# One stage of a decoder layer on one Trainium2 core: from pairs of tiles in a loop to a written-out pipeline of single tiles

## The chip, the cores and the metric

The kernel runs on one core of a Trainium2 chip. The time is device microseconds of one execution of the whole program. A core has five engines that each run their own list of instructions in order and wait for each other through semaphores: TensorE (PE in the profile, PEld for its weight loads), VectorE (DVE), ScalarE (ACT), GpSimd (POOL) and SyncE (SP), which here issues most DMA transfers. TensorE writes to PSUM, and its clock is granted at one of two levels, 1.2 or 2.4 GHz.

## The reference

A layer in three parts (autocorrelation, attention with a state, quantised feed-forward) for x of shape 2 x 1024 x 2048, so 2048 rows, 16 tiles of 128. The stage in question takes the attention's output, writes it into the state, and reads the state for the gated MLP behind it:

```python
def rat_read(res, W, gamma, beta, num_outputs):          # 512 groups of 4 columns, 2 outputs here
    y = jnp.einsum('blhc,hoc->bloh', res.reshape(b, l, H, C), W)
    yn = (y - y.mean(-1)) * rsqrt(y.var(-1) + EPS)
    return yn * gamma + beta

def rat_write(res, y, wod_w, wab_w, wab_b, du_w, du_b):
    o_d = y @ wod_w.T;  A_B = y @ wab_w.T + wab_b
    out, delta_low = o_d[..., :H], o_d[..., H:]           # 512 and 8 columns
    delta = softplus(delta_low @ du_w.T + du_b)
    A_neg = -softplus(A_logit)                            # A_logit, B_proj, B_skip: parts of A_B
    A_bar = exp(delta * A_neg)
    B_bar = (A_bar - 1) / (A_neg - SSM_EPS) * B_proj
    B_bar_skip = delta * B_skip
    return hs * [A_bar, 1] + out * [B_bar, B_bar_skip]    # 3 of 4 columns decay, the fourth adds

hidden = rat_write(hidden, attn_out, ...)
mlp_in = rat_read(hidden, mlp_read_w, mlp_read_g, mlp_read_b, 2)
```

## The kernel before

The program is a row of stages with a barrier of all engines between them: autocorrelation (names a_), query, key and value (b_), attention (c_), the stage of this case (d_, function pass_write_read), the MLP with its own write of the state (e_, pass_mlp) and the feed-forward (f_, with ef_ for memory that both share). Between stages data goes through device memory: this stage reads attn_t (attention, transposed) and h1 (the state's rows) and writes hs1 (new state) and y2_t (normalised reads, transposed).

Per tile the stage does the following. SP loads d_ot (attention) and d_hs (state). TensorE projects d_ot into out_ps (512 columns) and ab_ps (120 columns); ScalarE copies the former to d_od (L1625), VectorE adds a bias to the latter (the ab copy, L1631). TensorE turns eight low columns of it (L1639), ScalarE copies them (L1644), TensorE multiplies them into delta_ps (L1649), and VectorE adds a bias (the delta copy, L1653). ScalarE takes absolute value, exponential and logarithm (L1681, L1683, L1689); for 48 columns the logarithm is a polynomial of eleven VectorE instructions (L1663, L1666). VectorE then computes the softplus (L1699), a coefficient (L1704 to L1708) and the decay product (L1713), whose exponential ScalarE takes (L1717). GpSimd computes the drive, `od * coef` (L1727, the drive product), two products for the skip column (L1733, L1737), and adds the skip to the state's fourth column (L1740). VectorE updates the other three columns in place: plus drive, times decay, minus drive (three state updates, L1749 to L1754 before, L1763 to L1770 after, the same instructions). The tile is stored, TensorE turns it in 16 pieces into banks d_tp, ScalarE copies them to d_xt, TensorE reads with d_wr into two banks d_rd, ScalarE copies to d_y, VectorE takes statistics and normalises (reciprocal and two instructions to d_yn), TensorE turns the result, ScalarE applies gain and shift on the copy to d_yt, and SP stores it.

The kernel before does this for pairs of tiles. A list per engine says which part of the work runs for which pair, by a lag in pair steps:

```python
steps(sp,  [(load_hs, 1), (store_state, 2), (load_o, 0), (store_y, 3)])
steps(pe,  [(write, 0), (turn_state, 2), (read, 2), (deltas, 0), (turn_y, 2)])
steps(act, [(copy_out, 0), (decay, 1), (copy_state, 2), (copy_read, 2), (copy_low, 0), (roots, 2), (soft, 0), (copy_y, 2)])
steps(dve, [(plus, 1), (copy_ab, 0), (state, 1), (statistics, 2), (spin, 0), (normalise, 2)])
```

The first four steps are written out, four more run as two rounds of a loop, the last are written out again. There are two d_tp banks, two d_rd banks, and two ab_ps banks, one per tile of a pair. TensorE and ScalarE wait at the start for all constants; SP issues seven of them before the first d_ot.

Of the kernel before, what the change touches and what calls it, by code (L numbers as in the profile page):

```python
# [1775 lines left out]
def pass_write_read(nc, sem, attn_t, h1, w_out, du, du_bias, ab_bias, read_w, gains, shifts, hs1, y2_t):  # L1776

    N_OUT = 2
    with ExitStack() as ctx:
# [39 lines left out]
        hs1_out = [sem(f"d_hs1_out{q}") for q in range(2 * PAIR)]  # L1819
        y2_out = [sem(f"d_y2_out{r}") for r in range(PAIR)]  # L1820
        spare, spare_sp = sem("d_spare"), sem("d_spare_sp")

        XT_N, YT_N = KX // 4, N_OUT * HC // 4
        TP_STEP = PAIR * (XT_N + YT_N)

        def base(step):
            return (step - 2) * TP_STEP

        def turned(step, kind, r):

            return base(step) + {"x": (r + 1) * XT_N, "y": PAIR * XT_N + (r + 1) * YT_N}[kind]

        def steps(eng, stages):


            first = 4

            def step(s, parity, static):  # L1840
                for stage, lag in stages:
                    if not static or 0 <= s - lag < PAIRS:
                        stage(s - lag, (parity + lag) % 2)

            for s in range(first):
                step(s, s % 2, True)
            with eng.Fori(0, (PAIRS - first) // 2) as i:
                for parity in range(2):
                    step(first + i * 2 + parity, parity, False)
            for s in range(PAIRS, PAIRS + max(lag for _, lag in stages)):  # L1850
                step(s, s % 2, True)

        def place(parity, r):
            return parity * PAIR + r

        def times(g, parity):

            return (g - parity) * 8

        def later(g, value):  # L1860
            return 0 if isinstance(g, int) and g == 0 else value
# [4 lines left out]
        def _(sp):  # L1866
            sp.dma_start(wo[:], w_out.rearrange("(c p) o -> p c o", p=P)).then_inc(consts_in, 16)
            sp.dma_start(wr[:], read_w).then_inc(consts_in, 16)
            sp.dma_start(gain[:], gains).then_inc(consts_in, 16)
            sp.dma_start(shift[:], shifts).then_inc(consts_in, 16)  # L1870
            w.load_consts(sp, du, du_bias, ab_bias)

            def load_o(g, parity):
# [7 lines left out]
            def load_hs(g, parity):
                for r in range(PAIR):
                    q = place(parity, r)

                    wait(sp, hs1_out[q], times(g, parity))
                    alone(sp, spare_sp)
                    if not isinstance(g, int) or g > 1:
                        sp.wait_ge(tp_filled, turned(g, "x", r))
                        alone(sp, spare_sp)
                    sp.dma_start(hs[:, q, :], h1[bass.ds(g * PAIR * P + r * P, P), :]).then_inc(hs_in[q], 16)  # L1890

            def store_state(g, parity):
                for r in range(PAIR):
                    q = place(parity, r)
                    sp.wait_ge(w.state_done, g * PAIR + r + 1)
                    sp.wait_ge(w.skip_done, g * PAIR + r + 1)
                    alone(sp, spare_sp)
                    sp.dma_start(hs1[bass.ds(g * PAIR * P + r * P, P), :], hs[:, q, :]).then_inc(hs1_out[q], 16)
# [1073 lines left out]
```

## Time and profile before

| | |
|---|---|
| median of the runs | 2899.96 us (2899.65 to 2905.58, three runs) |
| the profiled execution | 2902.07 us, its span 2900.3 us |
| busy in the span | PE 84%, PEld 54%, DVE 51%, ACT 39%, POOL 39% |
| busy from 1247 to 1655 us (408 us) | PE 255.27, PEld 172.03, DVE 284.18, ACT 215.91, POOL 177.45 us |
| granted TensorE clock there | 0.73 of full speed |

The profile is of one execution. A line of its views names the engine, the line of the code, the operation, and out<-in by the program's names; in brackets stands how long the engine sat idle before it and what ended that. Shares over the whole span average over stages with different limits, so the stage is read by itself. A TensorE clock of 1.0 is 2.4 GHz, 0.5 is 1.2 GHz.

### The profile page before, as it was taken

How to read it: one execution, taken by the hardware profiler on the slowest of the kernel's cores; microseconds unless marked ns; L12 is line 12 of the kernel's file. 1: busy time of each engine (PE TensorE's matmuls, PEld its weight loads, DVE VectorE, ACT ScalarE, POOL GpSimd, SP SyncE). 2: the span in 40 equal slices, each digit the busy share in tenths (PEclk: the TensorE clock that was granted, in tenths of full speed). 3: DMA queues.
4: the chain of work that ended last, by engine and by line, in shares of the span. 5: the costliest groups of instructions: out<-in, count | busy, mean ns of one | idle time of the engine just before them, and what ended most of it. 6: DMA issues, size and time to landing. Idle time of an engine off the chain costs nothing. (4 is left out here: it accounts for less than half of the span.)

```text
span 2900.3 us, 38272 instructions
## 1 busy us (share of the span) xinstructions
PE 2435.4 (84%) x14016; PEld 1561.6 (54%) x14016; DVE 1472.5 (51%) x2749; ACT 1142.2 (39%) x1867; POOL 1125.0 (39%) x735
## 2 busy tenths in 40 slices
PE   5999958888879999846676599999999983599997
PEld 4666636555544444413454477777777761245553
DVE  1555543333435555448777302444444447377775
ACT  1222215444314444414656402323233232567772
POOL 7646300000028787845354101122121224565651
PEclk9999988999969999967776699999999996799998
DMA  5334233121221111033433460222221229545444
GB/s 203 119 142 145 87 108 137 62 94 58 71 85 39 61 53 41 34 121 102 146 118 128 132 220 1 89 72 87 73 87 59 87 87 225 123 97 124 115 96 115
DMA packets 109924, 293.08 MB, mean 101 GB/s; under 512 B 13985, under 2 KB 63649, under 8 KB 86862
## 3 DMA queue, kind: packets, MB, share of 16 engines
q1 hardware_dynamic: 97582, 245.98, 23.7%
q0 software_dynamic: 12192, 45.09, 7.9%
q8 instruction: 95, 1.56, 0.2%
q14 instruction: 55, 0.45, 0.0%
HBM read 219.38 MB, written 92.64 MB: 108 GB/s over the span
## 5 line engine op out<-in xcount | busy, mean ns | idle before, releaser
L1727 POOL TENSOR_TENSOR e_drive<-e_od,e_coef 128x1536 f32<-128x1536 f32 x16 | 68.5, 4278 | 639.7 <-DVE e_coef L1708 639.7
L2413 DVE TENSOR_TENSOR ef_xs<-e_up_ps,e_silu 128x256 f32<-128x256 f32 x128 | 53.1, 424 | 445.7 <-issue 161.5
L2302 PE MATMUL e_out_ps<-ef_wd_xb,ef_xs 128*128 128x512 f32 x512 | 265.8, 601 | 2.5 <-DVE ef_xs L2413 2.5
L2288 PE MATMUL e_gate_ps<-ef_inv,ef_wg 128*128 128x256 f32 x1024 | 246.3, 384 | 20.3 <-DMA ef_wu<-in_mlp_up 14.8
L2296 PE MATMUL e_up_ps<-ef_inv,ef_wu 128*128 128x256 f32 x1024 | 242.3, 380 | 0.0
L1495 ACT ACTIVATE c_p<-c_s_ps 128x1024 f32<-128x1024 f32 (+1 forms) x160 | 150.2, 939 | 225.9 <-PE c_s_ps L1446 224.0
L2288 PEld LDWEIGHTS e_gate_ps<-ef_inv,ef_wg 128*128 128x128 f32 x1024 | 187.0, 191 | 52.9 <-issue 25.7
L2296 PEld LDWEIGHTS e_up_ps<-ef_inv,ef_wu 128*128 128x128 f32 x1024 | 195.0, 190 | 26.7
L1382 POOL TENSOR_TENSOR c_total<-c_total,c_p 128x1024 f32<-128x1024 f32 x96 | 200.1, 2084 | 12.8 <-ACT c_p L1495 3.8
L376 PE MATMUL a_fw<-a_xt,a_dft 128*128 128x256 f32 x768 | 172.0, 385 | 12.3 <-ACT a_sq L447 11.6
L2365 ACT ACTIVATE e_silu<-e_gate_ps 128x256 f32<-128x256 f32 x128 | 46.3, 383 | 342.4 <-PE e_gate_ps L2288 342.1
L1523 DVE CUSTOM_DVE_ANT_0 c_junk<-c_row_ps,c_mask 128x128 bf16<-128x128 f32 (+3 forms) x256 | 115.0, 488 | 113.5 <-PE c_row_ps L1418 113.4
L924 PE MATMUL b_pj<-b_wq,b_yt 128*128 128x512 f32 x384 | 171.1, 602 | 1.5 <-ACT b_yt L979 1.5
L376 PEld LDWEIGHTS a_fw<-a_xt,a_dft 128*128 128x128 f32 x768 | 147.5, 193 | 38.6 <-ACT a_sq L447 14.3
L1418 PE MATMUL c_row_ps<-c_k,c_q 32*128 32x512 f32 (+3 forms) x768 | 153.9, 533 | 14.7 <-DMA c_v<-v 14.0
L2304 PEld LDWEIGHTS e_ab_ps<-ef_wd_xb,ef_xs 128*128 128x128 f32 x480 | 91.5, 191 | 115.3 <-issue 115.3
L869 POOL DMA_DIRECT2D q_t<-b_qkt x16 | 12.3, 772 | 362.6 <-ACT b_qkt L989 362.6
L2610 POOL TENSOR_TENSOR ef_xs<-ef_wd_xb,ef_inv 128x2048 f32<-128x2048 bf16 x30 | 126.8, 4229 | 40.7 <-ACT f_q L2714 40.7
L2686 PE MATMUL f_down_ps<-ef_wd_xb,f_qit 128*128 128x512 bf16 x512 | 123.5, 392 | 12.4 <-DVE f_res L2821 10.0
L1727 POOL TENSOR_TENSOR d_drive<-d_od,d_coef 128x1536 f32<-128x1536 f32 x16 | 62.9, 3932 | 181.0 <-DVE d_coef L1708 181.0
L924 PEld LDWEIGHTS b_pj<-b_wq,b_yt 128*128 128x128 f32 x384 | 73.8, 196 | 88.1 <-issue 86.1
L979 ACT ACTIVATE b_yt<-b_tp,b_shift,b_gain 128x128 f32<-128x128 f32 x192 | 68.9, 483 | 132.8 <-PE b_tp L896 132.8
(262 smaller groups left out, 5151.3 us busy)
## 6 DMA issues: line engine op xcount, KB each, us to landing
a_xf<-in_x_twice SPq DMA_DIRECT2D x16, 1024.0 KB, 6.0
a_xl<-in_x_twice SPq DMA_DIRECT2D x16, 1024.0 KB, 8.0
h<-a_xn SPq DMA_DIRECT2D x16, 1024.0 KB, 10.5
b_x<-h SPq DMA_DIRECT2D x16, 1024.0 KB, 7.1
d_hs<-h SPq DMA_DIRECT2D x16, 1024.0 KB, 6.5
hs<-d_hs SPq DMA_DIRECT2D x16, 1024.0 KB, 7.4
e_hs<-hs SPq DMA_DIRECT2D x16, 1024.0 KB, 4.9
e_res<-h SPq DMA_DIRECT2D x16, 1024.0 KB, 4.8
```

The lines of the kernel that those rows point to most:

```text
L376: last = nc.tensor.matmul(fw[kt % 2][:, part, :], dft[:, b * CH + c, (kt % CH) * P:(kt % CH + 1) * P], xt[:, b * CH + c, :], start=(c == c ...
L924: last = nc.tensor.matmul(bank[:], yt[:, r, o * HC + c, :], wq[:, o * HC + c, :], start=(c == 0), stop=(c == HC - 1))
L1382: nc.gpsimd.tensor_tensor(total, first, p[:, r % PT, :, x0:], ALU.add).then_inc(summed, 1)
L1418: nc.tensor.matmul(row_ps[:, place[t] % BANKS, 0:width], q[rows, s, i * P:(i + 1) * P], k[rows, s, half * KEYS:half * KEYS + width], start ...
L1495: nc.scalar.activation(p[:, r % PT, :, x0:W], s_ps[:, :, x0:W], ACT.Exp).then_inc(exp_ready, 1)
L1523: nc.vector.tensor_tensor_reduce(junk[:, place[t] % 4, 0:width], rows, mask[:, KEYS - width:], 1.0, -3e38, ALU.add, ALU.max, best).then_in ...
L1727: self.nc.gpsimd.tensor_tensor(out, od, coef, ALU.mult).then_inc(self.drive_ready, 1)
L2288: last = nc.tensor.matmul(gate_ps[n % 2][:, 0:N], wg[:, c, m * P:(m + 1) * P], y[:, g % 2, c, :], start=(c == 0), stop=(c == HC - 1))
L2296: last = nc.tensor.matmul(up_ps[n % 2][:, 0:N], wu[:, c, m * P:(m + 1) * P], y[:, g % 2, HC + c, :], start=(c == 0), stop=(c == HC - 1))
L2302: nc.tensor.matmul(out_ps[t % GT][:], lhs, wo[:, m, 0:H], start=(m == 0), stop=(m == MC - 1))
L2610: nc.gpsimd.tensor_tensor(xs[:, i, :], xb[:, t % 2, :], inv[:, i, :], ALU.mult).then_inc(xs_ready, 1)
L2686: last = nc.tensor.matmul(down_ps[n % 2][:], qit[:, k, :], wd[:, k, n * 512:(n + 1) * 512], start=(k == 0), stop=(k == KF - 1))
```

## The change

The loop and the pairs go. All engines are written out over 21 steps of one tile, and step s works on up to five tiles: projection of tile s, state of tile s-1, read of tile s-2, statistics of s-3, normalising of s-4, and the copy and store of s-5 behind it. Within a step each engine's list is in an order of its own, and parts of it are split: the state updates are placed one by one around the delta copy, and the read's four banks around the delta. There are three banks d_tp instead of two, one ab_ps bank instead of two, three buffers of d_ot and d_hs instead of four, one d_xt and three d_y. The polynomial runs over 48 columns of one tile instead of 96 of two. ScalarE copies a read bank with one instruction instead of two. In TensorE's projection the 120 ab columns come ahead of the 512. On SP the projection weights and the first d_ot go out ahead of the other constants, which have semaphores of their own and are waited for where they are first used.

```diff
-        tp = [ps(f"tp{i}", [P, 4, P]) for i in range(2)]
+        tp = [ps(f"tp{i}", [P, 4, P]) for i in range(TP)]
...
-        ab_ps = [ps(f"ab_ps{r}", [P, OD - H]) for r in range(PAIR)]
+        ab_ps = ps("ab_ps", [P, OD - H])
...
+            sp.dma_start(wo[:], w_out.rearrange("(c p) o -> p c o", p=P)).then_inc(wo_in, 16)
+            load_o(0)
             w.load_consts(sp, du, du_bias, ab_bias)
+            load_hs(0)
+            load_o(1)
+            sp.dma_start(wr[:], read_w).then_inc(wr_in, 16)
+            sp.dma_start(gain[:], gains).then_inc(affine_in, 16)
+            sp.dma_start(shift[:], shifts).then_inc(affine_in, 16)
+            load_hs(1)
+            for s in range(STEPS + 1):
+                load_o(s + 2)
+                store_y(s - 5)
+                store_state(s - 1)
+                load_hs(s + 1 if s else STEPS)
...
-            steps(pe, [(write, 0), (turn_state, 2), (read, 2), (deltas, 0), (turn_y, 2)])
+            for s in range(STEPS):
+                write(s)
+                turn_state(s - 2)
+                if is_tile(s):
+                    if s == 0:
+                        pe.wait_ge(w.consts_in, 48)
+                    w.pe_turn_low(pe, s, s % 2)
+                read(s - 2, 0)
+                read(s - 2, 1)
+                if is_tile(s):
+                    w.pe_delta(pe, s)
+                read(s - 2, 2)
+                read(s - 2, 3)
+                turn_y(s - 4)
...
-                        for i in range(N_OUT):
-                            last = nc.scalar.activation(out[:, i], bank[:, :, i, :], ACT.Copy)
-                        last.then_inc(rd_emptied, 1)
+                        nc.scalar.activation(out, rd[b % 2][:], ACT.Copy).then_inc(rd_emptied, 1)
...
+            for s in range(STEPS + 1):
+                copy_y(s - 5)
+                if is_tile(s):
+                    act.wait_ge(projected, s + 1)
+                    w.act_copy_out(act, s, s % 2, out_ps[:])
+                copy_state(s - 2)
+                if is_tile(s):
+                    w.act_copy_low(act, s)
+                if is_tile(s - 1):
+                    w.act_decay(act, s - 1, 0)
+                copy_read(s - 2)
+                if is_tile(s):
+                    w.act_soft(act, s, s % 2, 0)
+                root(s - 3)
```

VectorE, the middle of the stage. Before, one pair: from the second tile's decay product (L1713) to its first statistics; L1631 are the ab copies, L1749 to L1754 the state updates, L2057 to L2063 the statistics.

```order
L1713 TENSOR_TENSOR d_decay<-d_plus 128x1536
L1631 TENSOR_TENSOR d_spin<-d_ab_ps,d_ab_bias 128x120 x2
L1749 TENSOR_TENSOR d_hs<-d_hs,d_drive 128x512x3
L1752 TENSOR_TENSOR d_hs<-d_hs,d_decay 128x512x3
L1754 TENSOR_TENSOR d_hs<-d_hs,d_drive 128x512x3
L1749 TENSOR_TENSOR d_hs<-d_hs,d_drive 128x512x3
L1752 TENSOR_TENSOR d_hs<-d_hs,d_decay 128x512x3
L1754 TENSOR_TENSOR d_hs<-d_hs,d_drive 128x512x3
L2057 BN_STATS d_stats<-d_y 128x6 x2
L2061 BN_AGGR d_mv<-d_stats 128x2 x2
L2063 TENSOR_SCALAR d_var<-d_mv 128x2
```

After, one step: from the decay product of tile s-1 to the next step's polynomial (L1663); L2033 and L2037 normalise tile s-4, L2022 to L2027 are the statistics of s-3.

```order
L1713 TENSOR_TENSOR d_decay<-d_plus 128x1536
L1631 TENSOR_TENSOR d_spin<-d_ab_ps,d_ab_bias 128x120
L2033 RECIPROCAL d_rstd<-d_std 128x2
L2037 TENSOR_SCALAR d_yn<-d_y,d_mv,d_rstd 128x512 x2
L2022 BN_STATS d_stats<-d_y 128x6 x2
L2025 BN_AGGR d_mv<-d_stats 128x2 x2
L2027 TENSOR_SCALAR d_var<-d_mv 128x2
L1763 TENSOR_TENSOR d_hs<-d_hs,d_drive 128x512x3
L1653 TENSOR_TENSOR d_spin<-d_delta_ps,d_du_bias 128x512
L1767 TENSOR_TENSOR d_hs<-d_hs,d_decay 128x512x3
L1770 TENSOR_TENSOR d_hs<-d_hs,d_drive 128x512x3
L1663 TENSOR_SCALAR d_poly<-d_soft 128x48
```

Normalising and statistics now stand between the decay product and the first state update of the same tile, and the delta copy (L1653) between the first and the second.

ScalarE, the table loads. Before, one pair, from the roots (L2018) to the decay's exponential (L1717).

```order
L2018 ACT_TABLE_LOAD
L2018 ACTIVATE d_std<-d_var 128x2 x2
L1681 ACTIVATE d_soft<-d_spin 128x560
L1683 ACT_TABLE_LOAD
L1683 ACTIVATE d_soft<-d_soft 128x560
L1681 ACTIVATE d_soft<-d_spin 128x560
L1683 ACTIVATE d_soft<-d_soft 128x560
L1689 ACT_TABLE_LOAD
L1689 ACTIVATE d_soft<-d_soft 128x512 x2
L2035 ACTIVATE d_yt<-d_tp,d_shift,d_gain 128x128 x16
L1625 ACTIVATE d_od<-d_out_ps 128x512 x2
L1717 ACT_TABLE_LOAD
```

After, one step, from the exponentials of tile s to the decay of the same tile in the next step; L1995 is the root, L1970 the copy to d_yt, L1980 that of the turned state.

```order
L1681 ACTIVATE d_soft<-d_spin 128x560
L1683 ACTIVATE d_soft<-d_soft 128x560
L1689 ACT_TABLE_LOAD
L1689 ACTIVATE d_soft<-d_soft 128x512
L1995 ACT_TABLE_LOAD
L1995 ACTIVATE d_std<-d_var 128x2
L1970 ACTIVATE d_yt<-d_tp,d_shift,d_gain 128x128 x8
L1625 ACTIVATE d_od<-d_out_ps 128x512
L1980 ACTIVATE d_xt<-d_tp 128x512 x4
L1644 ACTIVATE d_low<-d_delta_ps 8x128
L1717 ACT_TABLE_LOAD
L1717 ACTIVATE d_decay<-d_decay 128x1536
```

Four loads per pair become three per tile: the root now stands behind the logarithm, so the exponential of the next tile finds its table loaded by the decay.

## Rows read from the trace of the kernel before

**Rows 1.** Order of time (start us, duration us, engine): first DMA, next stage.

```profile
1247.29 0.39 SPq L1867 DMA_DIRECT2D d_wo<-in_attn_out  x1
...
1650.73 0.20 POOL L183 MEMSET e_ident<- 128x128 f32 x1 [42.81 <-POOLq L178]
```

**Rows 2.** Middle: window, length, busy PE, PEld, DVE, ACT, POOL, clock, DMA.

```profile
1496.00:1541.00 45.00, 31.94 (x154) 21.97 (x155) 34.85 (x48) 27.80 (x61) 22.32 (x9) 0.77 0.38 128
```

**Rows 3.** In order of time, GpSimd (POOL), the middle.

```profile
1495.94 4.30 POOL L1727 TENSOR_TENSOR d_drive<-d_od,d_coef 128x1536 f32<-128x1536 f32 x1 [22.62 <-DVE d_coef L1708]
1500.19 1.76 POOL L1733 TENSOR_TENSOR d_skip<-d_plus,d_spin 128x512 f32<-128x512 f32 x1
...
1514.95 2.94 POOL L1740 TENSOR_TENSOR d_hs<-d_hs,d_skip 128x512 f32<-128x512 f32 x1
...
1540.25 4.30 POOL L1727 TENSOR_TENSOR d_drive<-d_od,d_coef 128x1536 f32<-128x1536 f32 x1 [22.36 <-DVE d_coef L1708]
```

**Rows 4.** In order of time, VectorE (DVE), the same stretch.

```profile
1494.02 0.74 DVE L1699 SCALAR_TENSOR_TENSOR d_plus<-d_spin,d_soft 128x560 f32<-128x560 f32 x1 [0.31 <-DVE d_soft L1666]
...
1495.63 1.75 DVE L1713 TENSOR_TENSOR d_decay<-d_plus 128x1536 f32<-128x1536 f32 x1
1497.30 3.53 DVE L1699 SCALAR_TENSOR_TENSOR d_plus<-d_spin,d_soft 128x560 f32<-128x560 f32 x1
...
1508.44 0.28 DVE L1631 TENSOR_TENSOR d_spin<-d_ab_ps,d_ab_bias 128x120 f32<-128x120 f32 x1 [3.21 <-PE d_ab_ps L1963]
...
1516.41 3.10 DVE L1749 TENSOR_TENSOR d_hs<-d_hs,d_drive 128x1536 f32<-128x1536 f32 x1
...
1526.23 1.29 DVE L2057 BATCH_NORM_STATS2 d_stats<-d_y 128x6 f32<-128x512 f32 x2 [1.34 <-ACT d_y L2003]
...
1528.03 0.68 DVE L1653 TENSOR_TENSOR d_spin<-d_delta_ps,d_du_bias 128x512 f32<-128x512 f32 x1
...
1532.61 1.00 DVE L2080 TENSOR_SCALAR d_yn<-d_y,d_mv,d_rstd 128x512 f32<-128x512 f32 x2 [0.15 <-DVE d_rstd L2076]
```

**Rows 5.** In order of time, VectorE in the next stage.

```profile
1829.85 0.18 DVE L1663 TENSOR_SCALAR e_poly<-e_soft 128x48 f32<-128x48 f32 x1
...
1832.50 0.42 DVE L2413 TENSOR_TENSOR ef_xs<-e_up_ps,e_silu 128x256 f32<-128x256 f32 x1
```

**Rows 6.** In order of time, the last stage, GpSimd and VectorE.

```profile
2522.23 4.09 POOL L2610 TENSOR_TENSOR ef_xs<-ef_wd_xb,ef_inv 128x2048 f32<-128x2048 bf16 x1
...
2525.13 1.75 DVE L2813 TENSOR_SCALAR f_inter<-f_up 128x1024 bf16<-128x1024 f32 x1 [1.22 <-ACT f_up L2743]
...
2549.86 0.68 DVE L2813 TENSOR_SCALAR f_inter<-f_up 128x1024 bf16<-128x1024 f32 x1
```

**Rows 7.** In order of time, the start of the stage.

```profile
1251.09 0.95 SPq L1878 DMA_DIRECT2D d_ot<-attn_t  x2
1256.57 5.86 PE L1960 MATMUL d_out_ps<-d_wo,d_ot 128*128 128x512 f32 x8 [15.48 <-DMA d_ot<-attn_t]
...
1263.41 0.60 ACT L1625 ACTIVATE d_od<-d_out_ps 128x512 f32<-128x512 f32 x1 [21.66 <-PE d_ab_ps L1963]
...
1268.54 0.27 PE L1639 MATMUL d_delta_ps<-d_ident,d_spin 128*8 128x128 f32 x1
...
1270.70 0.69 DVE L1653 TENSOR_TENSOR d_spin<-d_delta_ps,d_du_bias 128x512 f32<-128x512 f32 x1 [1.67 <-PE d_delta_ps L1649]
...
1275.10 0.67 ACT L1681 ACTIVATE d_soft<-d_spin 128x560 f32<-128x560 f32 x1 [1.63 <-DVE d_spin L1653]
...
1276.49 1.28 ACT L1689 ACT_TABLE_LOAD   x1
```

**Rows 8.** In order of time, the end of the stage.

```profile
1621.96 1.09 PE L1940 MATMUL d_tp<-d_ident,d_hs 128*128 128x128 f32 x4 [0.41 <-ACT d_yt L2035]
...
1628.71 7.26 PE L1951 MATMUL d_rd<-d_wr,d_xt 128*128 128x64 f32 x64
...
1640.47 5.73 ACT L2035 ACTIVATE d_yt<-d_tp,d_shift,d_gain 128x128 f32<-128x128 f32 x16 [1.87 <-PE d_tp L1978]
```

More of the change, by code:

```diff
@@ L1818, in pass_write_read, with is_tile @@
         var_ready, std_ready, yn_ready = sem("d_var_ready"), sem("d_std_ready"), sem("d_yn_ready")
[L1819 to L1861, printed above, removed]
+        hs1_out = [sem(f"d_hs1_out{q}") for q in range(HB)]
+        y2_out = [sem(f"d_y2_out{q}") for q in range(2)]
+        def is_tile(t):
+            return 0 <= t < TILES
+        x_place, y_place, at = {}, {}, 0
+        for s in range(STEPS):
+            if is_tile(s - 2):
+                x_place[s - 2] = at
+                at += 4
+            if is_tile(s - 4):
+                y_place[s - 4] = at
+                at += 2
         block = ctx.enter_context(nc.Block())
@@ L1881, in load_hs @@
[L1881 to L1898, printed above, removed]
@@ L1915, in _ @@
             identity(nc, pool, ident[:], ident_zero, ident_ready)
[L1917 to L1923 removed]
+            for t in range(TILES):
+                pool.wait_ge(hs_in[t % HB], t // HB * 16 + 16)
+                w.pool_drive(pool, t, t % 2, 0, hs[:, t % HB, :])
@@ L1949, in read, with _, copy_y @@
+        @block.scalar
+        def _(act):
+            def copy_y(t):
+                if is_tile(t):
+                    if t == 0:
+                        act.wait_ge(affine_in, 32)
+                    wait(act, y2_out[t % 2], t // 2 * 16)
+                    for b in range(2):
+                        place = y_place[t] + b
+                        act.wait_ge(tp_filled, place + 1)
                         for c in range(4):
                             k = 4 * b + c
-                            last = nc.tensor.matmul(bank[:, c, :, :], xt[:, r, k, :], wr[:, k, :], start=True, stop=True)
@@ L2063, in statistics @@
-                    nc.vector.tensor_scalar(var[:, r, :], mv[:, r, :, 1], LN_EPS, None, ALU.add).then_inc(var_ready, 1)
-                    s.end()
-            def copy_ab(g, parity):
-                for r in range(PAIR):
-                    dve.wait_ge(projected, g * PAIR + r + 1)
-                    w.dve_copy_ab(dve, g * PAIR + r, place(parity, r), ab_ps[r][:])
-            def normalise(g, parity):
-                for r in range(PAIR):
-                    t = g * PAIR + r
-                    s = Steps(dve, norm_steps, t, N_OUT)
+                        ss.done(nc.vector.bn_aggr(out=mv[:, t % 2, i, :], in_=stats[:, t % 2, i, :]))
@@ L2075, in normalise @@
+                    ss.settle()
+                    nc.vector.tensor_scalar(var[:, t % 2, :], mv[:, t % 2, :, 1], LN_EPS, None, ALU.add) \
+                        .then_inc(var_ready, 1)
+            def normalise(t):
+                if is_tile(t):
                     dve.wait_ge(std_ready, t + 1)
-                    s.done(nc.vector.reciprocal(rstd[:, r, :], std[:, r, :]))
-                    s.settle()
-                    wait(dve, tp_filled, later(g, turned(g + 1, "y", r)))
+                    sn.done(nc.vector.reciprocal(rstd[:, t % 2, :], std[:, t % 2, :]))
+                    sn.settle()
+                    wait(dve, tp_filled, y_place[t - 2] + 2 if t >= 2 else 0)
```

295 lines of the change are left out of this document (134 added, 161 removed).

## The prediction

> **What bounds the kernel now.** I read the instructions in order of time first, to place the stage: its first DMA goes out at 1247.29 us, the next stage starts at 1650.73 [rows 1]. Then the busy times of a stretch in its middle, then GpSimd's and VectorE's instructions there, then the two ends. In the 45 us of the middle VectorE is busy 34.85, TensorE 31.94 at a mean granted clock of 0.77, ScalarE 27.80, GpSimd 22.32 [rows 2]: VectorE has the most to do, and no engine is full. GpSimd's drive product comes back after 1540.25 - 1495.94 = 44.3 us [rows 3]: a pair of tiles costs 44.3 us, a tile 22.2.
>
> Two things are to be seen in the rows. First, VectorE's work of a tile, without waits: the correction and decay coefficients take 3.28 (1494.02 to 1497.30, of it 1.61 up to the decay product), the copy of the ab columns 0.28, statistics 1.80 (1526.23 to 1528.03), the delta copy 0.68, two normalising instructions 1.00 and some 0.3 for the reciprocal ahead, and three state updates as wide as the decay product, 1.75 each [rows 4]. The logarithm's polynomial over 48 columns, as the change runs it, is in the next stage: 1829.85 to 1832.50, 2.65 [rows 5]. Sum: 2.65 + 3.28 + 0.28 + 1.80 + 0.68 + 1.3 + 5.25 = 15.2 us.
>
> Second, VectorE and GpSimd hold each other up. The drive product starts at 1495.94, while the decay product runs to 1497.38, and ends at 1500.24: 2.86 after that. The next VectorE instruction (1497.30) ends at 1500.83, 0.59 after the drive, though alone it takes 0.74; GpSimd's next ends 1.12 after that [rows 3, 4]. A state update that starts at 1516.41 ends at 1519.51, 1.62 after GpSimd's add (1517.89). So such instructions run one at a time, the waiting one going next, and need 0.14 less than alone once they may. GpSimd's share of a tile is 2.86 for the drive, 1.12 for each skip product (the second taken as the first, same shape) and about 1.45 for the add.
>
> Whether the normalising instruction is held too decides most here. It never meets GpSimd in this stage. The nearest row is another single-tensor one: in the last stage a tensor_scalar that takes 0.68 alone takes 1.75 when it starts beside GpSimd's product, and ends 0.56 after it [rows 6]. I take it as held. Statistics (one tensor, six results out of 512 elements) and the two copies from PSUM I take as free; were the statistics held behind a skip product, that is 1.1 per step, 15 us in all, and inside the range. The Trainium skill, GPSIMD Engine Reference, Specifications, names two kinds of VectorE instruction that contend with GpSimd: those with two SBUF inputs, and those in a two-port mode. By that rule normalising is held and a step costs the 19.3 below, without it the 17.6 of the first rival; the trace agrees with the rule in rows 4 and 6.
>
> **The change part by part.**
>
> *The middle.* Both kernels compute the same per tile; the new one waits differently. I follow VectorE through step s, which works on four tiles. 0: polynomial of tile s-1, to 2.7. Coefficients: decay product from 4.3 to 6.0. The drive of s-1 has been ready since 4.6, is held to 6.0, runs to 8.9. Meanwhile: ab copy of tile s to 6.3, reciprocal, normalise of s-4 ready at 6.6 and held to 8.9; its first half ends at 9.3; GpSimd's first skip product takes 1.12, to 10.4; the second half ends at 10.8; the second skip product runs to 12.0 beside the statistics of s-3, to 12.6. GpSimd's add lasts to 13.5 and holds the first state update, to 15.1 (15.3 with the small variance instruction held as well). Delta copy of tile s to 15.9, second and third update to 19.3. A step costs **19.3 us**, 15.2 of it work and 4.1 holding.
>
> Steps 1 to 3 have no normalising: the first update follows the drive, 8.9 + 1.62 = 10.5, then the two engines alternate, 1.12 + 1.62 + 1.12 + 1.62, and the add's 1.45 holds the next polynomial: 17.4. All: 3 x 17.4 + 13 x 19.3 = 303.1 us for 16 tiles.
>
> What must stay hidden in 19.3 us. ScalarE: 27.80 / 2 = 13.9 per tile [rows 2], plus one table load of 1.28 [rows 7], three per tile instead of four per pair: 15.2. The exponentials of tile s start behind the delta copy at 15.9 and are done 1.4 later, before the next polynomial. TensorE: 31.94 / 2 = 16.0 [rows 2]. The projection of s+1 can start behind the turning of the normalised tile, about 13, and ends at 20 even at the 6.84 of the first tile [rows 7]; it is wanted at 6.0 of the next step, 25.3. The delta of tile s needs the ab copy (6.3), turn, low copy and delta, 2.16 (1268.54 to 1270.70 [rows 7]), and two banks of the read, 7.26 / 8 = 0.91 each [rows 8]: ready at 10.3, or, all doubled at 1.2 GHz, at 14.2; wanted at 15.1. The ab copy's present wait for TensorE, 3.21 [rows 4], goes; late next is GpSimd's drive.
>
> SP: the load of the next state waits behind the store of this one, at a step's end, and is wanted by GpSimd more than a step later; the attention tiles are issued two steps ahead. Behind such a wait only the next step's transfers are queued. On ScalarE the copies of the normalised tile now head a step, with the projection's and the state's copies behind them; what they wait for was turned in the step before. Both cost nothing; if a load came a whole step late, 19 us.
>
> *The start.* Today seven constants go out ahead of the first attention tile: 1247.29 to 1251.09 [rows 1, 7], and TensorE starts 5.5 us after that, at 1256.57 [rows 7]. Now that tile goes out second, at about 1247.7: start at 1253.2. Its projection takes 1263.41 - 1256.57 = 6.84, to 1260.0; the ab copy 0.28; turn, copy, delta and delta copy 1268.54 to 1271.39, 2.85; the two exponential steps 1.39 (1275.10 to 1276.49 [rows 7]). Step 1 begins at **1264.5**. The second tile's projection is off this path.
>
> *The end.* After step 16 (1264.5 + 303.1 = 1567.6) the last tile still has to be turned, four banks at 1.09, read, 7.26 / 2 = 3.6, and copied, 0.5 [rows 8]: 8.5. Then root 0.3, normalising of tile 14 1.3, statistics of tile 15 1.8, root 0.2, normalising 1.3: 13.4. Turning, and the copies of tile 14 and 15 one behind the other, 5.73 / 2 = 2.9 each [rows 8]: 18.3. The store and the handover take 1650.73 - 1646.20 = 4.5 [rows 1, 8]. End at 22.8: the next stage starts at **1590.4**.
>
> *Sum.* 1650.7 - 1590.4 = 60.3 us earlier. The stages behind are untouched. 2902.07 (the profiled execution) - 60.3 = 2841.8; the median of the runs lies 2.1 below that execution: **2840 us**.
>
> *Bounds.* The middle lies between 15.2 per step (no holding) and 15.2 + 2.86 + 2 x 1.12 + 1.45 = 21.8 (all of GpSimd's work held against VectorE); 19.3 is what the order of the rows gives. Start and end, from sums of rows in one order: 3 us either way each.
>
> **The rivals.**
>
> *Normalising is not held* (it uses one tensor only). Then drive, normalising and statistics run side by side, the first update starts at 9.5, and the two engines alternate to the end: 17.6 per step. 13 x 1.7 = 22 less: **2818**. For it: no row of this stage. Against: the tensor_scalar of rows 6.
>
> *ScalarE and TensorE take over as a loop.* In a step ScalarE waits for TensorE at the turned state, and at read banks 2 and 3, which stand behind the delta. With TensorE at 1.2 GHz there, four banks come at 1.09 [rows 8] where a copy takes 0.60 (the projection's, same shape [rows 7]), 2.0 more; delta and two banks take 2.2 + 3.6 less the two copies that run meanwhile, 0.9, 4.9 more. The round is 15.2 + 2.0 + 4.9 = 22.1 per step, 13 x 2.8 = 36 more: **2876**. For it: the clock stands at 0.77, not 1. Against: this takes the lower level at both places of every step, and ScalarE's own 15.2 leaves 4 us.
>
> *TensorE stays at the lower level and becomes the bound; slower than before.* 16.0 us at 0.77 is 12.3 at 2.4 GHz and 24.6 at 1.2. Sixteen steps of 24.6 are 393.6, 90 more: **2930**. It decides from a mean step of (303.1 + 60.3) / 16 = 22.7 us on. For it: the 0.77 itself, and that TensorE still pauses for every bank. Against: a mean of 0.77 is the high level for half of the present stage, with longer pauses. The Trainium skill, TensorE: Matmul & The Clock Gate, A second HAM failure mode: psum-queue depth-cycling, tells of a kernel that cycled through PSUM banks, paused briefly between groups and went back and forth between the levels. By that rule a step would be dearer than the forecast's, up to this rival's; here the granted clock of the middle will tell.
>
> *Nothing moves*, because the loads or the handover set the next stage's start: 2900. Against: no row of the middle waits for a load [rows 3, 4].
>
> **How the numbers follow.** Forecast 0.52, normalising not held 0.18, the ScalarE and TensorE loop 0.20, TensorE low 0.05, nothing moves 0.03, a gain past the first rival 0.02. The range takes the first and second rival and some 4 us for start and end: 2813 to 2880, leaving out about 0.15. This measurement can tell 0.2%, 6 us. Faster 0.92, same 0.03, slower 0.05.
>
> **What would show it.** The drive's distance in the middle, 19.3 us; normalising instructions of some 2.7 and 1.5 us beside GpSimd instead of 0.54; the first polynomial at 1264.5; the next stage's first DMA at 1590. A distance near 17.6 with short normalising shows the first rival; VectorE waiting for the delta or for the exponentials, with a clock below 0.77, the second or third. Wrong altogether if ScalarE or TensorE ends most of VectorE's idle time.

## The result, and the profile after

The changed kernel took **2837.11 us** (median of 4 runs, 2836.46 to 2838.12) against 2902.45 for the kernel before on the same chip (4 runs, 2899.65 to 2905.58): ratio 0.9777, 95% interval 0.9764 to 0.9791. The profiled execution took 2836.46 us, its span is 2834.7.

The stage's bounds, in order of time (start us, duration us, engine), as in [rows 1]:

```profile
1246.47 0.39 SPq L1866 DMA_DIRECT2D d_wo<-in_attn_out  x1
...
1588.61 0.20 POOL L183 MEMSET e_ident<- 128x128 f32 x1 [30.28 <-POOLq L178]
```

It is 342.1 us long where it was 403.4 [rows 1]: **61.3 us saved in it**. The two spans differ by 65.6. Of the other 4.3 us, 0.8 lie ahead of the stage and 3.5 behind it, 2900.3 - 1650.73 = 1249.6 against 2834.7 - 1588.61 = 1246.1. The code there is the same. In the runs below that part takes 1246.6 to 1251.4 and the stage starts between 1244.3 and 1252.6, so I compare lengths of the stage, and give the ratio of whole times beside them.

GpSimd in the middle, as in [rows 3], in order of time:

```profile
1454.63 4.29 POOL L1727 TENSOR_TENSOR d_drive<-d_od,d_coef 128x1536 f32<-128x1536 f32 x1 [10.29 <-DVE d_coef L1708]
1458.88 1.45 POOL L1733 TENSOR_TENSOR d_skip<-d_plus,d_spin 128x512 f32<-128x512 f32 x1
1460.40 1.34 POOL L1737 TENSOR_TENSOR d_skip<-d_skip,d_od 128x512 f32<-128x512 f32 x1
1461.82 1.52 POOL L1740 TENSOR_TENSOR d_hs<-d_hs,d_skip 128x512 f32<-128x512 f32 x1
1473.63 4.29 POOL L1727 TENSOR_TENSOR d_drive<-d_od,d_coef 128x1536 f32<-128x1536 f32 x1 [10.29 <-DVE d_coef L1708]
```

The drive comes back after 19.00 us; it was 44.3 for two tiles. Without normalising (steps 1 to 3) it is 17.36. VectorE in the same step, as in [rows 4 and 5]:

```profile
1454.32 1.75 DVE L1713 TENSOR_TENSOR d_decay<-d_plus 128x1536 f32<-128x1536 f32 x1
1455.99 0.28 DVE L1631 TENSOR_TENSOR d_spin<-d_ab_ps,d_ab_bias 128x120 f32<-128x120 f32 x1
1456.18 0.15 DVE L2033 RECIPROCAL d_rstd<-d_std 128x2 f32<-128x2 f32 x1
1456.37 4.24 DVE L2037 TENSOR_SCALAR d_yn<-d_y,d_mv,d_rstd 128x512 f32<-128x512 f32 x2
1460.54 1.27 DVE L2022 BATCH_NORM_STATS2 d_stats<-d_y 128x6 f32<-128x512 f32 x2
...
1462.12 1.24 DVE L2027 TENSOR_SCALAR d_var<-d_mv 128x2 f32<-128x2 f32 x1
1463.27 1.75 DVE L1763 TENSOR_TENSOR d_hs<-d_hs,d_drive 128x1536 f32<-128x1536 f32 x1
1464.94 0.68 DVE L1653 TENSOR_TENSOR d_spin<-d_delta_ps,d_du_bias 128x512 f32<-128x512 f32 x1
1465.54 1.74 DVE L1767 TENSOR_TENSOR d_hs<-d_hs,d_decay 128x1536 f32<-128x1536 f32 x1
1467.38 1.76 DVE L1770 TENSOR_TENSOR d_hs<-d_hs,d_drive 128x1536 f32<-128x1536 f32 x1
1469.06 0.18 DVE L1663 TENSOR_SCALAR d_poly<-d_soft 128x48 f32<-128x48 f32 x1
```

No row has an idle time before it: VectorE is never without work. But two rows are long. Normalising takes 4.24 where two such instructions took 1.00 [rows 4]: its first half ends 0.3 after the drive (1458.92), its second 1.4 after that, with a skip product between the two. The variance instruction, 128x2, takes 1.24 and ends with GpSimd's add (1463.34). At the end of the stage, where GpSimd has nothing left to do, the same instructions are short: normalising takes 1.00 in the last three tiles, the variance 0.17 in the last two. Statistics beside a skip product take what they take alone (1.27, against 1.29 in [rows 4]).

Stretches of one step each (as in [rows 2]: length, busy PE, PEld, DVE, ACT, POOL, TensorE's granted clock, DMA):

```profile
1359.60:1378.60 19.00, 19.00 (x74) 14.58 (x74) 18.31 (x30) 13.87 (x27) 8.55 (x4) 0.60 0.46 152
...
1473.60:1492.60 19.00, 15.00 (x77) 10.76 (x76) 18.31 (x30) 14.23 (x27) 8.55 (x4) 0.87 0.47 150
...
1530.60:1549.60 19.00, 15.00 (x59) 11.62 (x58) 18.31 (x30) 13.87 (x27) 8.55 (x4) 0.50 0.35 129
```

The granted clock is 0.60 in the first of these steps and 0.87 in the second, TensorE's busy time 19.0 and 15.0, and both are 19.00 long. The third, at 0.50, has no projection left in it (59 matmul records). At 0.60 TensorE is busy for the whole step, so it has little room left there, though VectorE does not wait for it in any of these steps.

### The profile page after: what moved, and what is told of

It reads as the page before. It is cut to its first block and busy times, and to the rows that moved or that the text cites. A ratio compares the mean times of both kernels' runs of the same rounds, so it can differ in the third digit from the quotient of the medians.

```text
span 2834.7 us, 37971 instructions
## 1 busy us (share of the span) xinstructions
PE 2462.2 (87%) x14016; PEld 1598.1 (56%) x14016; DVE 1479.6 (52%) x2837; ACT 1154.1 (41%) x1820; POOL 1091.8 (39%) x735
## 5 line engine op out<-in xcount | busy, mean ns | idle before, releaser
L2246 PE MATMUL e_gate_ps<-ef_inv,ef_wg 128*128 128x256 f32 x1024 | 246.1, 383 | 21.2 <-DMA ef_wu<-in_mlp_up 15.7
```

The costliest lines, as they stand in the source:

```text
L2246: last = nc.tensor.matmul(gate_ps[n % 2][:, 0:N], wg[:, c, m * P:(m + 1) * P], y[:, g % 2, c, :], start=(c == 0), stop=(c == HC - 1))
```

## The experiments

Each is the changed kernel with one edit. "Step" is the distance of two decay products from step 4 on, "stage" the length as above; each ratio is to the kernel before on the same chip (medians 2901.66 to 2902.85). One of skip_dve's four runs took 2883.48 us, which makes its interval wide. The diffs are shortened to the lines that matter.

| run | step, us | stage, us | median, us | ratio to before (95%) |
|---|---|---|---|---|
| changed kernel | 19.0 | 342.1 | 2837.11 | 0.9777 (0.9764 to 0.9791) |
| norm_act | 17.9 to 18.7 | 339.5 | 2838.51 | 0.9778 (0.9761 to 0.9794) |
| skip_dve | 19.4 | 344.1 | 2847.93 | 0.9847 (0.9778 to 0.9915) |
| pool_none | 18.8 to 20.3 | 344.7 | 2843.11 | 0.9800 (0.9783 to 0.9816) |
| norm_act_skip_dve | 18.7 | 343.7 | 2843.72 | 0.9798 (0.9781 to 0.9814) |
| skip_stats | 17.8, two of 18.1 and 18.3 | 324.3 | 2821.88 | 0.9726 (0.9701 to 0.9750) |
| old_order | 21.2 to 21.6 | 377.8 | 2878.45 | 0.9913 (0.9887 to 0.9939) |
| norm_late | 18.5 and 19.0 | 338.3 | 2837.12 | 0.9778 (0.9761 to 0.9794) |
| delta_late | 20.7 | 369.5 | 2867.25 | 0.9881 (0.9865 to 0.9898) |
| act_plus | 19.0 and 19.4, then 21.5 to 21.7 | 378.3 | 2874.50 | 0.9899 (0.9870 to 0.9927) |
| act_plus_small | 19.0 | 342.3 | 2841.77 | 0.9800 (0.9783 to 0.9816) |
| tp2 | 19.0 | 342.4 | 2841.27 | 0.9795 (0.9778 to 0.9811) |
| consts_first | 19.0 | 344.5 | 2841.51 | 0.9789 (0.9763 to 0.9814) |

### Is it holding that makes the step?

**norm_act**, normalising on ScalarE:

```diff
-    nc.vector.tensor_scalar(yn[:, t % 2, i, :], y[:, t % 3, i, :], mv[:, t % 2, i, 0:1], rstd[:, t % 2, i:i + 1], ...)
+    nc.vector.scalar_tensor_tensor(out=nb[:, t % 2, :], in0=mv[:, t % 2, :, 0], scalar=-1.0, in1=rstd[:, t % 2, :], ...)
+    nc.scalar.activation(yn[:, t % 2, i, :], y[:, t % 3, i, :], ACT.Identity, bias=nb[...], scale=rstd[...])
```

> The changed kernel, but the two normalising instructions of a tile run on ScalarE (Identity with scale and bias) instead of VectorE, which only works out the bias, 128x2. My theory (VectorE sets the step, and 3.2 of the 4.24 us of normalising in it is time that GpSimd's products hold it): without it VectorE's step is like steps 1 to 3 of the changed kernel, 17.36 us against 19.0, some 17.4 to 17.9; 13 steps give 14 to 21 us less, about 2818 us. ScalarE carries 15.2 + 1.3 = 16.5 us and stays hidden. Rival (ScalarE and TensorE are the loop that sets 19.0): ScalarE's 1.3 more are added to a step, 17 us slower, about 2854. Rival (normalising was not held, only shown long): 1.0 less per step, 13 us less.

Measured: 17.9 to 18.7 us, most steps longer than expected. VectorE in order of time:

```profile
1473.43 2.58 DVE L2048 SCALAR_TENSOR_TENSOR d_nb<-d_mv,d_rstd 128x2 f32<-128x2 f32 x1
...
1485.81 0.19 DVE L1663 TENSOR_SCALAR d_poly<-d_soft 128x48 f32<-128x48 f32 x1 [0.69 <-ACT d_soft L1683]
```

The hold did not go away: the 128x2 instruction that works out the bias now stands next to the drive and takes 2.58 us; in the last three tiles, without GpSimd, it takes 0.16. The second state update now stands beside GpSimd's add and takes 2.48 instead of 1.75. And with 1.5 us more on ScalarE the polynomial waits for the exponentials in 9 steps, 0.4 to 0.7 each. My expectation forgot that whatever comes behind the ab copy inherits the drive.

**skip_dve**, **pool_none** and **norm_act_skip_dve**, work taken off GpSimd:

```diff
 # skip_dve; pool_none moves the drive as well; norm_act_skip_dve joins it with norm_act
-    w.pool_drive(pool, t, t % 2, 0, hs[:, t % HB, :])
+    nc.gpsimd.tensor_tensor(drive, od, coef, ALU.mult)
 ...
     state(s - 1, 2)
+    skip(s - 1)    # both skip products and the add, on VectorE
```

> The changed kernel, but GpSimd keeps only the drive product; both skip products and the add (128x512 each) run on VectorE behind the state updates. My theory (work of GpSimd next to VectorE's two-input instructions is not parallel work, one holds the other): VectorE gains some 1.8 us of work per step and loses the holding by skip products and add, 1.12 + 1.45 and about 1.1 on the small variance instruction; what is left is the drive's 2.86, minus what lies beside the copy from PSUM and the reciprocal. Step 18.0 us instead of 19.0, 13 to 16 us less, about 2823. Rival (GpSimd's work is free and VectorE's instructions are merely long): 19.0 + 1.8 = 20.8 us a step, 29 us slower, about 2866.

> The changed kernel, but GpSimd computes nothing per tile: drive product (128x1536), skip products and add all run on VectorE. My theory: VectorE's work alone is 15.2 + 1.75 + 1.8 = 18.8 us a step and nothing is held: the step stays near 19.0 although 3.5 us of work moved onto the engine that sets it; 0 to 8 us less, about 2833. VectorE busy for nearly all of the step, normalising at 0.5 us each and updates at 1.7. Rival (GpSimd's work was free beside VectorE): 19.0 + 3.5 = 22.5 us a step, 56 us slower, about 2893.

> Both edits: normalising on ScalarE, and skip products and add on VectorE, so that only the drive is left on GpSimd. My theory: VectorE's work is 15.2 - 1.0 + 1.8 = 16.0 us, and the drive holds it for 2.86 less the 0.5 us of copy and reciprocal beside it: 18.0 or less, if nothing else becomes the bound; that is about the step of normalising on ScalarE alone, since the drive now holds the first state update instead of normalising. 16 to 20 us less than the changed kernel, about 2818. If both savings added up (holding is a sum over instructions, not set by the order), 16.5 us a step, about 2797. If ScalarE (16.5 us of work) and TensorE take over, 19 us a step or more.

skip_dve, VectorE in order of time:

```profile
1465.74 3.29 DVE L2043 TENSOR_SCALAR d_yn<-d_y,d_mv,d_rstd 128x512 f32<-128x512 f32 x2
...
1470.55 0.17 DVE L2033 TENSOR_SCALAR d_var<-d_mv 128x2 f32<-128x2 f32 x1
...
1476.43 0.68 DVE L2062 TENSOR_TENSOR d_skip<-d_plus,d_spin 128x512 f32<-128x512 f32 x1
1477.15 0.69 DVE L2065 TENSOR_TENSOR d_skip<-d_skip,d_od 128x512 f32<-128x512 f32 x1
1477.88 1.10 DVE L2068 TENSOR_TENSOR d_hs<-d_hs,d_skip 128x512 f32<-128x512 f32 x1
1478.88 0.19 DVE L1663 TENSOR_SCALAR d_poly<-d_soft 128x48 f32<-128x48 f32 x1
```

pool_none, the same rows:

```profile
1463.49 1.00 DVE L2034 TENSOR_SCALAR d_yn<-d_y,d_mv,d_rstd 128x512 f32<-128x512 f32 x2
...
1466.01 0.17 DVE L2024 TENSOR_SCALAR d_var<-d_mv 128x2 f32<-128x2 f32 x1
```

norm_act_skip_dve:

```profile
1474.12 2.57 DVE L2054 SCALAR_TENSOR_TENSOR d_nb<-d_mv,d_rstd 128x2 f32<-128x2 f32 x1
```

With GpSimd idle, normalising takes 1.00 and the variance 0.17: the long rows were holding, that is, waiting inside the instruction for GpSimd's. From these the account of a step can be closed:

- The changed kernel: 19.0 - (4.24 - 1.00) - (1.24 - 0.17) = **14.7 us of work, 4.3 of holding**. Skip products and add cost VectorE 1478.88 - 1476.43 = 2.45.
- skip_dve: 14.7 + 2.45 + (3.29 - 1.00) = 19.4.
- pool_none: 14.7 + 2.45 + 1.67 (the drive) = 18.8, its step where VectorE did not wait; in four it waited for the delta.
- norm_act_skip_dve: 14.7 - 0.9 (normalising gone) + 2.45 + 2.5 (the bias instruction, held) = 18.75.
- norm_act: 14.7 - 0.9 + 2.5 + 0.9 (the variance, held) + 0.7 (the second update, held) = 17.9, its step where VectorE did not wait.

All four come out as measured, though the terms are taken from rows of these same runs; the step of the next run, skip_stats, was worked out before it ran. The rival (GpSimd's work is free) falls: it wanted 20.8 and 22.5. My own numbers fell too. For skip_dve's 18.0 I had put 1.8 for 2.45, and taken credit for the drive's neighbours which stand there only in another order. norm_act_skip_dve's 18.0 again forgot the bias instruction, and pool_none's stage is 2.6 us longer, not up to 8 shorter. That other order was the next run.

**skip_stats**: skip_dve, and what is not held stands beside the drive.

```diff
-    normalise(s - 4)
     statistics(s - 3)
+    normalise(s - 4)
+    variance(s - 3)
```

> GpSimd keeps only the drive, as in the run before with that edit, and VectorE takes the two statistics of tile s-3 (not held) ahead of normalising; the variance instruction (held) goes behind it. My theory, an account of holding: VectorE's work is 14.7 us (19.0 less 3.24 at normalising and 1.07 at the variance) plus 2.45 for skip products and add; the drive needs 2.86 alone, of which the ab copy, statistics and reciprocal cover 2.0, so some 0.9 holds normalising: step 18.0 us, against 19.4 with normalising first. 13 x 1.0 less than the changed kernel's, about 2826 us. Rival (the order of instructions beside the drive does not matter): 19.4 us, about 2845. Rival (ScalarE with TensorE stand just below 19 us and take over): VectorE waits for the exponentials or for the delta, step 18.4 to 19.

VectorE in order of time:

```profile
1446.60 1.75 DVE L1713 TENSOR_TENSOR d_decay<-d_plus 128x1536 f32<-128x1536 f32 x1
1448.27 0.28 DVE L1631 TENSOR_TENSOR d_spin<-d_ab_ps,d_ab_bias 128x120 f32<-128x120 f32 x1
1448.46 1.28 DVE L2028 BATCH_NORM_STATS2 d_stats<-d_y 128x6 f32<-128x512 f32 x2
...
1450.10 1.84 DVE L2046 TENSOR_SCALAR d_yn<-d_y,d_mv,d_rstd 128x512 f32<-128x512 f32 x2
```

Statistics run at their own pace beside the drive, and normalising is held 0.84 instead of 2.29: 17.8 us, 0.2 below the account's 18.0. **2821.88 us is faster than both kernels**; its interval lies wholly below the changed kernel's.

### What the order on VectorE is worth

**old_order**, **norm_late**, **delta_late**, VectorE's step:

```diff
 # old_order
-    normalise(s - 4)
-    statistics(s - 3)
     state(s - 1, 0)
-    w.dve_spin(dve, s, s % 2)
     state(s - 1, 1)
     state(s - 1, 2)
+    statistics(s - 3)
+    w.dve_spin(dve, s, s % 2)
+    normalise(s - 4)
```

```diff
 # norm_late
-    normalise(s - 4)
 ...
     state(s - 1, 2)
+    normalise(s - 4)
```

```diff
 # delta_late
     state(s - 1, 0)
-    w.dve_spin(dve, s, s % 2)
     state(s - 1, 1)
     state(s - 1, 2)
+    w.dve_spin(dve, s, s % 2)
```

> The changed kernel, but with VectorE's step in the order of the kernel before: coefficients, ab copy, three state updates, statistics, delta copy, normalising. My theory: VectorE then waits 2.65 us for the drive itself, and two skip products hold the updates, 2 x 1.12; the add runs beside the statistics. 14.7 + 2.65 + 2.24 - 0.3 = 19.3 us a step from those, and the delta copy, now 1.2 us before the step's end, lets the exponentials (1.45) come late by 0.3 to 0.5: 19.4 to 19.9 us against 19.0, 13 to 20 us more, about 2852. Rival (the order on VectorE brings nothing, the gain is all in the single tiles and the five in flight): 2837. Rival (the order brings most of the gain, as the delta copy's place sets the loop): near the 22.2 us per tile of before, 2885.

> The changed kernel with one move: VectorE's normalising of tile s-4 goes from the head of the step to its end, behind the state updates. In the run with the old order the step is 21.2 to 21.6 us, and the ab copy waits 1.2 us for the projection. Theory A (TensorE's queue carries it: it turns the normalised tile ahead of the next projection, so late normalising makes the projection late, then the ab copy, the drive and the first update): the waits of the old order come back, the ab copy 1 to 1.7 us for the projection and the first update 1 to 2 us for the drive, step 20.5 to 21.5 us, 2860 to 2875 us. Theory B (only the delta copy's place matters): normalising costs 1.0 instead of 4.24 there and the step is at most 19.0, 2837 us or less.

> The changed kernel with one move: VectorE's delta copy goes behind the three state updates, so that it is the last of the step. Theory A: the two exponential steps on ScalarE take 0.67 + 0.67 + 0.1 behind it, and the polynomial that heads VectorE's next step waits for them: 1.4 us more per step, 20.4 us, 16 x 1.4 = 23 us more, 2860. TensorE and the projection are not touched, the ab copy waits for nothing. Theory B (the place is indifferent, since the exponentials run ahead in another buffer): 2837.

old_order, in order of time, TensorE, ScalarE and VectorE:

```profile
1476.71 1.97 PE L1940 MATMUL d_tp<-d_ident,d_yn 128*128 128x128 f32 x8 [5.20 <-DVE d_yn L2037]
...
1480.16 4.72 PE L1906 MATMUL d_out_ps<-d_wo,d_ot 128*128 128x512 f32 x8
...
1484.92 0.60 ACT L1625 ACTIVATE d_od<-d_out_ps 128x512 f32<-128x512 f32 x1 [1.72 <-PE d_out_ps L1906]
1484.92 0.28 DVE L1631 TENSOR_TENSOR d_spin<-d_ab_ps,d_ab_bias 128x120 f32<-128x120 f32 x1 [1.92 <-PE d_out_ps L1906]
...
1485.96 2.75 DVE L1763 TENSOR_TENSOR d_hs<-d_hs,d_drive 128x1536 f32<-128x1536 f32 x1 [0.76 <-POOL d_drive L1727]
...
1490.50 2.55 DVE L1767 TENSOR_TENSOR d_hs<-d_hs,d_decay 128x1536 f32<-128x1536 f32 x1 [1.79 <-ACT d_decay L1717]
```

TensorE stands 5.2 us before the normalised tile, and the projection queued behind it comes late. The ab copy's wait for it costs nothing by itself: without it the first update would wait for the drive that much longer (1.92 + 0.76 here, 2.65 expected). What costs is ScalarE's queue: it copies the projection late, the decay's exponential stands behind that copy, and the second update waits for it, 1.79 here and 13.0 over 11 steps. I had summed VectorE alone (19.4 to 19.9) and missed this; 21.2 to 21.6 is nearer to the last rival's 22.2. norm_late, VectorE:

```profile
1488.27 1.00 DVE L2037 TENSOR_SCALAR d_yn<-d_y,d_mv,d_rstd 128x512 f32<-128x512 f32 x2
...
1497.19 0.28 DVE L1631 TENSOR_TENSOR d_spin<-d_ab_ps,d_ab_bias 128x120 f32<-128x120 f32 x1 [2.00 <-PE d_out_ps L1906]
```

The ab copy's wait comes, 17.1 us over 11 steps, as theory A has it; but normalising is not held there, and the step is theory B's. The stage is 3.8 us shorter, the whole time with 2837.12 the same. delta_late:

```profile
1489.36 0.68 DVE L1653 TENSOR_TENSOR d_spin<-d_delta_ps,d_du_bias 128x512 f32<-128x512 f32 x1
1491.48 0.19 DVE L1663 TENSOR_SCALAR d_poly<-d_soft 128x48 f32<-128x48 f32 x1 [1.44 <-ACT d_soft L1683]
```

The wait is the 1.44 expected, in every step, and 0.3 more go in the new neighbours: 27.4 us over the stage. So of the 61.3 us, 377.8 - 342.1 = **35.7 hang on VectorE's order**, and the rest, 25.6, is there with the old order.

Where each part lies, the traces show. I cut the stage at VectorE's first polynomial and at the end of its last state update. VectorE in the kernel before, in order of time:

```profile
1276.50 0.21 DVE L1663 TENSOR_SCALAR d_poly<-d_soft 128x96 f32<-128x96 f32 x1 [1.44 <-ACT d_soft L1683]
...
1609.56 1.76 DVE L1754 TENSOR_TENSOR d_hs<-d_hs,d_drive 128x1536 f32<-128x1536 f32 x1
```

VectorE in old_order:

```profile
1267.79 0.19 DVE L1663 TENSOR_SCALAR d_poly<-d_soft 128x48 f32<-128x48 f32 x1 [1.44 <-ACT d_soft L1683]
...
1599.25 2.88 DVE L1770 TENSOR_TENSOR d_hs<-d_hs,d_drive 128x1536 f32<-128x1536 f32 x1
```

| us | start | middle | end |
|---|---|---|---|
| kernel before | 29.2 | 334.8 | 39.4 |
| old_order | 17.5 | 334.3 | 25.9 |
| changed kernel | 18.6 | 298.7 | 24.9 |

With the old order the middle is as long as it was for pairs. Single tiles, with more of them in flight, win 11.7 us at the start and 13.5 at the end, and next to nothing between; the middle's gain is there only with the new order. Of the earlier start 2.3 us are the load order's (consts_first below); no run splits the rest further.

In the order it is the delta copy's place that pays. Normalising and statistics at the head pay where the delta copy is late (369.5 against 377.8), and normalising at the head pays nothing where it is early (342.1 against 338.3).

### How far ScalarE and TensorE are from taking over

**act_plus** (n = 4) and **act_plus_small** (n = 2), extra copies at the head of ScalarE's step:

```diff
+    for k in range(n):
+        nc.scalar.activation(idle[:], wo[:, 0, 0:H], ACT.Copy)
     copy_y(s - 5)
```

> The changed kernel with four extra copies of 128x512 on ScalarE at the head of a step (steps 4 to 19), each behind the one before; their output is not used. 4 x (0.63 + 0.1) = 2.9 us more work for ScalarE. My theory (VectorE sets the step, ScalarE has 4.4 us of waits in it, and its exponentials are done 2.05 us before the polynomial wants them): most of it disappears in ScalarE's waits for TensorE and for the delta; 0 to 1 us per step, 0 to 13 us in all, 2837 to 2850. Rival (ScalarE and TensorE are a loop that sets 19.0): 2.9 us more in each of 12 to 16 steps, 35 to 46 us, about 2878.

> Two extra copies on ScalarE at a step's head instead of four: 1.3 us more work. In the changed kernel the exponentials end 1.70 to 2.05 us before the polynomial wants them. If that is ScalarE's real slack, all of it is hidden: step 19.0, 2837 to 2839 us. If ScalarE and TensorE are a loop of about 19 us of their own, as the run with four copies (21.7 us with 2.6 us added) would have it: 1.2 us more per step, some 15 to 18 us, 2854.

act_plus, ScalarE and VectorE in order of time:

```profile
1482.07 0.38 ACT L1991 ACTIVATE d_y<-d_rd 128x256 f32<-128x256 f32 x1 [3.34 <-PE d_rd L1932]
...
1485.45 0.19 DVE L1663 TENSOR_SCALAR d_poly<-d_soft 128x48 f32<-128x48 f32 x1 [1.06 <-ACT d_soft L1683]
...
1488.78 2.60 ACT L2003 ACTIVATE d_idle<-d_wo 128x512 f32<-128x512 f32 x4
```

1.3 us vanish; 2.6 us cost 2.7 per step, where I had expected 0 to 1. In the changed kernel the exponentials end 1.70 to 2.05 us before the polynomial in the middle steps; with 1.3 added still 0.64 to 2.04; with 2.6 the polynomial waits for them in 11 steps, 10.9 us in all, and the delta copy for the delta in 10 of them, 14.2. So the slack is real, and with ScalarE and TensorE another bound is close behind it. Why 0.6 to 0.9 over the slack costs 2.7 stays open: the granted clock was 0.66 in each of those steps instead of 0.60 to 0.87, and ScalarE (at the read banks, 3.34 above) and VectorE (at the delta) both wait for TensorE, but no run separates clock and waits.

### The small parts

**tp2** and **consts_first**:

```diff
-    TP, HB = 3, 3
+    TP, HB = 2, 3
```

> The changed kernel with two transpose banks instead of three. My theory: VectorE sets the step, and TensorE's waits for a bank lie in its own slack: step 19.0 in the middle; the last tile's turning at the end may take 0.5 to 1 us more; 2837 to 2839 us. Rival: TensorE turns later, reads later, and the delta comes late for VectorE: VectorE waits for the delta or for the exponentials, 0.5 us or more per step, 2845 or more.

```diff
     sp.dma_start(wo[:], ...)
-    load_o(0)
-    w.load_consts(sp, du, du_bias, ab_bias)
-    load_hs(0)
-    load_o(1)
     sp.dma_start(wr[:], read_w)  # gain, shift
+    w.load_consts(sp, du, du_bias, ab_bias)
+    load_o(0)
+    load_o(1)
+    load_hs(0)
```

> The changed kernel with the SP queue's constants all issued ahead of the first attention tile and the first state, as in the kernel before. My theory: the first projection and with it the first polynomial come 3.5 to 4 us later than the 18.6 us after the stage's first DMA, and the whole stage with them, since nothing in the middle can take it up: about 2841, within what a measurement can tell; the trace has to show it. Rival: the projection waits for its weights and not for the tile, no change at the first polynomial.

The third bank is worth nothing that shows: step 19.0, stage 0.3 longer. The load order is worth 2.4 us of the stage, not 3.5 to 4: the first polynomial starts 20.9 us after the stage's first DMA instead of 18.6, and the stage is longer by as much. In the whole time neither can be told, as both intervals overlap the changed kernel's.

## Why the prediction was right, and where it missed

Forecast 2840, measured 2837.11. By its own steps:

- **The middle.** Forecast 17.4 and 19.3 us a step, measured 17.36 and 19.0. Normalising was held as computed (2.7 + 1.5 against 4.24), and 4.1 us of holding was 4.3. GpSimd's add held the small variance instruction (1.24), and the first update behind it ran unheld (1.75), where the forecast had the update held. The term that was off is the work: 15.2, in truth 14.7, mostly because I added the rows' durations while a row starts up to 0.1 before the one ahead ends (1467.38 + 1.76 = 1469.14, next at 1469.06). From the first polynomial (1265.03) to the end of the last update (1563.72): 298.7 us, forecast 303.1.
- **The rule on contention** (the Trainium skill, GPSIMD Engine Reference, Specifications): VectorE instructions with two SBUF inputs or in a two-port mode contend with GpSimd. The runs agree for two inputs: 2.57 us for a 128x2 instruction with two, 0.16 without GpSimd. An instruction with a single input was held too (the variance, 1.24 against 0.17), but no run shows whether it ran in a two-port mode; statistics, also with one, were unmoved. The first rival, 2818, fell with normalising's 4.24.
- **The start** was 1.4 us late, 18.6 after the first DMA against 17.2: the first attention tile needed 6.34 from its issue (1246.91) to TensorE's start (1253.25), where I took 5.5 from [rows 7], and its projection 7.4 instead of 6.84. In order of time:

```profile
1246.91 0.50 SPq L1844 DMA_DIRECT2D d_ot<-attn_t  x1
...
1253.25 2.03 PE L1903 MATMUL d_ab_ps<-d_wo,d_ot 128*128 128x120 f32 x8 [12.98 <-DMA d_ot<-attn_t]
1255.07 5.50 PE L1906 MATMUL d_out_ps<-d_wo,d_ot 128*128 128x512 f32 x8
...
1265.03 0.19 DVE L1663 TENSOR_SCALAR d_poly<-d_soft 128x48 f32<-128x48 f32 x1 [1.44 <-ACT d_soft L1683]
```

- **The end** was 2.1 us late, 24.9 against 22.8. I read the last tile at 7.26 / 2 = 3.6, from a row that ran at a granted clock of 1.00, the upper level (2.4 GHz); it took 6.93 at 0.50, the lower one (1.2 GHz). Turning it took less than summed, 3.67 against 4.36:

```profile
1561.96 1.76 DVE L1770 TENSOR_TENSOR d_hs<-d_hs,d_drive 128x1536 f32<-128x1536 f32 x1
...
1563.78 3.67 PE L1919 MATMUL d_tp<-d_ident,d_hs 128*128 128x128 f32 x16 [2.96 <-DVE d_hs L1770]
...
1567.24 6.93 PE L1930 MATMUL d_rd<-d_wr,d_xt 128*128 128x64 f32 x32
```

- **The sum.** 343.1 us forecast for the stage, 342.1 measured: 3.5 too few at the ends and 4.4 too many in the middle nearly cancel, and 4.3 us of the measured gain lie outside the stage, where none was forecast. That the whole came within 3 us is in part luck; the step, 19.3 against 19.0, is not.
- **What had to stay hidden** stayed hidden, but "ScalarE's own 15.2 leaves 4 us" was wrong. ScalarE is busy 14.2, and what counts is not its busy time but when the exponentials are done behind the last read: 1.7 to 2.05 us of slack, as act_plus and act_plus_small show. So the second rival was closer than the argument against it allowed: 2.6 us more work on ScalarE gave a step of 21.7. That this is near the rival's 22.1 does not confirm its sum, which had no added work in it.
- **TensorE's clock.** The third rival's doubt was right about the clock (0.50 to 0.87 from step to step) and wrong about its price. The Trainium skill, TensorE: Matmul & The Clock Gate, A second HAM failure mode: psum-queue depth-cycling, tells of going back and forth between the levels; the trace agrees (0.60 and 0.87 in two steps). It made no step dearer here: 19.00 at both, since VectorE sets it. At 0.60 TensorE was busy for the whole step, so more work there might have made it count; no run tried that.
- **What was not weighed.** I summed VectorE's new order as given and asked only what must be ready; that 35.7 of the 61.3 us hang on it, 27.4 on the delta copy's place alone, came from the runs. So did it that single tiles without that order leave the middle as long as it was.

## What to carry to other kernels

When two engines hold each other, cost a step as work plus holding, and look at which instruction stands next to the long one: moving it away only hands the hold to the next, even a 128x2 one, unless one that is not held takes the place. An order of instructions on the bounding engine has to be followed through the queues of the others; a late result holds up whatever stands behind its reader there, here the next tile's projection and through it the decay. Slack is the distance between a result and its reader, not the busy share.

## What the runs showed of the hardware

The length of a VectorE instruction says nothing of what holding costs it: the bias instruction of 128x2 elements took 2.57 us beside the drive product and 0.16 with GpSimd idle. Taking all of GpSimd's work onto VectorE (18.8 us a step where VectorE does not wait, stage 344.7) is about as fast as sharing it (19.0, stage 342.1): the 8.55 us that GpSimd is busy per step, part of them held, bring next to nothing. Left with the drive alone, and with statistics beside it, it does help (17.8).
